# Both token tiles of an output group in one visit between two attention steps

## What was changed

A `cond` job of the loop now does both tiles of its group in one visit, so six groups have one entry in the table where they had two. The visits move to steps 67, 86, 91, 98, 115 and 119. The bookkeeping for a first tile that neither takes nor hands over the bank goes. The matmuls and their operands are the same.

```diff
...
-                66: ("cond", 0, 0), 68: ("cond", 0, 1), 71: ("qk", 3, 0, 0), 73: ("qk", 3, 0, 1), 75: ("qk", 3, 1, 0), 77: ("qk", 3, 1, 1),
-                80: ("norm", 3), 82: ("ffn", 0), 84: ("cond", 1, 0), 86: ("cond", 1, 1), 90: ("cond", 2, 0), 92: ("cond", 2, 1),
-                94: ("ffn", 1), 97: ("cond", 3, 0), 99: ("cond", 3, 1), 102: ("ffn", 2), 107: ("ffn", 3),
-                114: ("cond", 4, 0), 115: ("cond", 4, 1), 118: ("cond", 5, 0), 120: ("cond", 5, 1), 122: ("ffn", 4)}
...
+                67: ("cond", 0), 71: ("qk", 3, 0, 0), 73: ("qk", 3, 0, 1), 75: ("qk", 3, 1, 0), 77: ("qk", 3, 1, 1),
+                80: ("norm", 3), 82: ("ffn", 0), 86: ("cond", 1), 91: ("cond", 2),
+                94: ("ffn", 1), 98: ("cond", 3), 102: ("ffn", 2), 107: ("ffn", 3),
+                115: ("cond", 4), 119: ("cond", 5), 122: ("ffn", 4)}
...
-                if g in spare_at and not (spare_at[g][0] == "cond" and spare_at[g][2] == 0):
+                if g in spare_at:
                     empty_spare(spare_at[g])
                 if g % KT == KT - 1:
                     normalise(g // KT)
...
-                elif not (kind == "cond" and name[2] == 1):
+                else:
                     pe.wait_ge(spare_free, n)
...
-                    ins = cond_rows(bank[:, name[2] * H:(name[2] + 1) * H], name[1], name[2])
-                    if name[2] == 0:
-                        return
+                    for t in range(2):
+                        ins = cond_rows(bank[:, t * H:(t + 1) * H], name[1], t)
...
```

More of the change, by code:

```diff
@@ L99, in adaln_ffn_program @@
                 45: ("qk", 2, 1, 1), 48: ("norm", 2), 50: ("skip", 0), 53: ("skip", 1), 64: ("ffnT",),
-                66: ("cond", 0, 0), 68: ("cond", 0, 1), 71: ("qk", 3, 0, 0), 73: ("qk", 3, 0, 1), 75: ("qk", 3, 1, 0), 77: ("qk", 3, 1, 1),
-                80: ("norm", 3), 82: ("ffn", 0), 84: ("cond", 1, 0), 86: ("cond", 1, 1), 90: ("cond", 2, 0), 92: ("cond", 2, 1),
-                94: ("ffn", 1), 97: ("cond", 3, 0), 99: ("cond", 3, 1), 102: ("ffn", 2), 107: ("ffn", 3),
-                114: ("cond", 4, 0), 115: ("cond", 4, 1), 118: ("cond", 5, 0), 120: ("cond", 5, 1), 122: ("ffn", 4)}
-    fills = [name for g, name in sorted(spare_at.items()) if not (name[0] == "cond" and name[2] == 0)]
+                67: ("cond", 0), 71: ("qk", 3, 0, 0), 73: ("qk", 3, 0, 1), 75: ("qk", 3, 1, 0), 77: ("qk", 3, 1, 1),
+                80: ("norm", 3), 82: ("ffn", 0), 86: ("cond", 1), 91: ("cond", 2),
+                94: ("ffn", 1), 98: ("cond", 3), 102: ("ffn", 2), 107: ("ffn", 3),
+                115: ("cond", 4), 119: ("cond", 5), 122: ("ffn", 4)}
+    fills = [name for g, name in sorted(spare_at.items())]
     spare = {name: n for n, name in enumerate(fills)}
[L106 to L109, removed]
+    AFTER = [u for u in range(U) if ("cond", u) not in spare]
     LATE_FFN = [u for u in range(U) if ("ffn", u) not in spare and u not in AFTER]
@@ L838, in quantise @@
                     ins.then_inc(bank_read, 1)
-                    dve.wait_ge(bank_read, spare["cond", u, 1] + 1)
+                    dve.wait_ge(bank_read, spare["cond", u] + 1)
                 else:
```

## What the kernel has to compute

```
...
        x = x * s1[:, None, :]
...
        x = (x - mu) * jax.lax.rsqrt(var + EPS_IN)
...
        attn = jnp.einsum('bhqd,bhkd->bhqk', q, k) * scale
        attn = jax.nn.softmax(attn, axis=-1)
        out = jnp.einsum('bhqk,bhkd->bhqd', attn, v).transpose(0, 2, 1, 3).reshape(B, S, H)
        out = jnp.einsum('bsh,oh->bso', out, w_weight) * w_dc[:, None, :]
        skip = jnp.einsum('bsh,oh->bso', skip, u_weight) * u_dc[:, None, :]
        return out + skip
...
        x_q = mxfp4_pseudo_quant(x, delta_act)
        w_q = mxfp4_pseudo_quant(weight, delta_w.reshape(-1, 1))
        return jnp.einsum('bsd,od->bso', x_q, w_q) + bias
...
    x = x + _L0_ffn_ref(_L0_cond_ref(x, ...), ...)
```

## Baseline

| | |
|---|---|
| time, median of 3 runs | 374.79 us (374.32 to 375.76) |
| profiled execution: time; span | 375.95 us; 374.2 us |
| busy share of the span | TensorE 88%, ScalarE 69%, VectorE 51%, GpSimd 15% |
| chain that ended last | TensorE 74%, VectorE 14%, ScalarE 4% |
| groups of one visit: first and last | `cond` of group 0 at step 66; `ffn` of group 4 at step 122 |

### Profiler output for the unedited kernel

The page is one execution under the profiler, slowest core; times in us unless marked ns, Lnnn a source line. Parts: engine busy times, 40 slices in busy tenths (PEclk is TensorE's granted clock), DMA queues, the critical chain, the costliest instruction groups (busy, mean ns, idle before and its releaser), DMA issues.

```text
span 374.2 us, 5297 instructions
## 1 busy us (share of the span) xinstructions
PE 328.6 (88%) x1984; PEld 130.2 (35%) x1984; DVE 189.7 (51%) x465; ACT 258.6 (69%) x296; POOL 55.4 (15%) x54
## 2 busy tenths in 40 slices
PE   0599299999289999999998999998999999999944
PEld 0446123232023443323322422343344332443632
DVE  1848822849846322426285273344454543345493
ACT  2546289688449876878899586887678799687200
POOL 4206300107000000220400022200202200022020
PEclk9999669999779999999999999999999999999976
DMA  7706862000670540017307100270047010001002
GB/s 220 243 0 123 197 155 92 1 2 2 42 228 14 134 92 2 0 39 188 115 0 192 37 14 2 67 188 2 15 101 172 17 56 2 0 16 42 2 0 85
DMA packets 15541, 27.10 MB, mean 72 GB/s; under 512 B 7696, under 2 KB 9360, under 8 KB 15120
## 3 DMA queue, kind: packets, MB, share of 16 engines
q1 hardware_dynamic: 15120, 25.58, 26.9%
q10 hardware_dynamic: 192, 0.52, 0.8%
q0 software_dynamic: 192, 0.52, 0.7%
HBM read 6.96 MB, written 2.10 MB: 24 GB/s over the span
## 4 chain that ended last, share of the span: by engine, by line
PE 74%; DVE 14%; ACT 4%; SPq 3%; DMA 3%; issue 2%; DVEq 0%; ACTq 0%
PE ps L1155 31%; PE ps L1137 20%; PE ps L964 8%; PE ps L1000 4%; PE ps L1004 3%; SPq L299 3%; PE ps L1013 3%; DVE pv_scaled L821 2%; PE ps L982 2%; ACT probs L611 2%; DMA probs<-in_x_dram 2%; DVE pv_T L811 1%; PE ps L956 1%; PE ps L990 1%; DMA k_stack<-parts 1%
## 5 line engine op out<-in xcount | busy, mean ns | idle before, releaser
L611 ACT ACTIVATE probs<-ps 128x1024 f32<-128x1024 f32 x256 | 239.5, 1051 | 70.7 <-PE ps L1137 70.5
L1155 PE MATMUL ps<-probs,v_cur 128*32 128x512 f32 x1024 | 138.7, 615 | 4.1 <-DVE pv_T L811 3.8
L1137 PE MATMUL ps<-q_stack,k_stack 64*128 64x512 f32 x512 | 98.4, 460 | 7.6 <-DMA k_stack<-parts 7.1
L1137 PEld LDWEIGHTS ps<-q_stack,k_stack 64*128 64x128 f32 x512 | 41.2, 189 | 119.5 <-ACT probs L611 89.9
L1155 PEld LDWEIGHTS ps<-probs,v_cur 128*32 128x32 f32 x1024 | 20.5, 108 | 52.8 <-issue 38.1
L964 PE MATMUL ps<-xn_T,wqk_T 128*128 128x512 f32 x64 | 34.0, 663 | 1.7 <-ACT xn_T L547 1.7
L821 DVE TENSOR_TENSOR pv_scaled<-pv_T,pv_inverse 32x256 f32<-32x256 f32 x64 | 33.9, 529 | 1.2
L811 DVE STREAM_TRANSPOSE pv_T<-ps 128x512 f32<-128x512 f32 x16 | 11.4, 715 | 44.8 <-PE ps L1155 44.8
L492 POOL TENSOR_TENSOR squares<-parts 128x1024 bf16<-128x1024 f32 x6 | 11.4, 1895 | 92.6 <-DVE parts L866 92.6
L503 POOL TENSOR_TENSOR late<-ffn_tmp 128x512 f32<-128x512 f32 x7 | 8.9, 1275 | 106.2 <-DVE ffn_tmp L753 106.2
L866 DVE TENSOR_SCALAR parts<-ps,demod 128x512 fp32r<-128x512 f32 x12 | 8.9, 742 | 30.7 <-PE ps L964 28.3
(11 more groups left out here) (118 smaller groups left out, 218.3 us busy)
## 6 DMA issues: line engine op xcount, KB each, us to landing
q_stack<-parts SPq DMA_DIRECT2D x60, 128.0 KB, 2.8
k_stack<-parts SPq DMA_DIRECT2D x60, 128.0 KB, 3.0
x_res<-in_x_dram SPq DMA_DIRECT2D x3, 1024.0 KB, 5.0
out_dram<-late SPq DMA_DIRECT2D x8, 256.0 KB, 2.6
probs<-in_x_dram SPq DMA_DIRECT2D x2, 512.0 KB, 6.8
styles<-in_cond_dram SPq DMA_DIRECT2D x2, 256.0 KB, 5.8
q_stack<-parts ACTq DMA_DIRECT2D x4, 128.0 KB, 5.2
k_stack<-parts POOLq DMA_DIRECT2D x4, 128.0 KB, 5.8
```

Of the source, the lines that this page charges most:

```text
L611: nc.scalar.activation(probs[:, at:at + 2 * BANK], ps[:, bank:bank + 2, :].rearrange("p a n -> p (a n)"), ACT.Exp, scale=SCALE).then_inc(e ...
L1137: ins = nc.tensor.matmul(ps[:, 2 * (i % S_BUFS) + tile, :], k_stack[rows, a, h, kt * P:(kt + 1) * P], q_stack[rows, a, h, qh * BANK:(qh + ...
L1155: ins = nc.tensor.matmul(ps[j * HEAD_W:(j + 1) * HEAD_W, PV_BANK, :], v_cur[:, a, kt, j, :], probs[:, at:at + BANK], start=(kt == 0), stop ...
```

## Timing with the edit

Change in run time: +0.91%.

The kernel takes 378.67 us (median of 12 runs, 376.84 to 380.52), against 375.11 us (12 runs) for the kernel before: ratio 1.0091, 95% interval 1.0068 to 1.0113. That is 3.6 us slower, and 0.5 us beyond the range. The profiled execution took 379.26 us, its span is 377.5 us (374.2 before). Lines of `kernel.py` up to the spare jobs stand three lower than before (L1004 is L1001 now), those in the steps four (L1155 is L1151).

The account below looks back on a forecast made before the run. TensorE was taken to set the pace in the stretch that changes, with short stops for VectorE. The terms -1.4 - 1.0 + 3.5 + 0.3 = +1.4 us on 374.8 gave 376.2 us, range 374.0 to 378.2.

Parts of the forecast that it names:

- The main cause: Step 120's values wait while VectorE quantises group 5 (4.51 us) and transposes the chunk (0.64): a new stop of 3.5 us.
- two gains: No wait for the spare bank at step 67, -1.4 us; second tiles without a switch in six visits, about -1.0 us.
- losses elsewhere: Longer gaps between visits, in which ScalarE may come to limit TensorE: 0.3 us allowed.
- The failed step: The new stop at step 120 was charged +3.5 us in the sum, its length alone.
- The stop taken as unchanged: Group 1 stays at step 86 and keeps its stop; the sum has no term for it.
- The bad case: Neither gain arrives, ScalarE holds the pace ahead of step 67, the stop stays whole: 378.6 us; slower had chance 0.34.

## Review

### Why the prediction had the mechanism right and the time wrong

**The main cause was named.** VectorE takes its work in the order of the steps and empties the spare bank before it normalises. With group 5 done in step 119, the last of a chunk, its quantisation stands ahead of the transposition that frees the bank of the values, and TensorE stopped for 3.56 us (3.5 forecast). This stop, with the half clock behind it, is the main cause of the 3.6 us by which the kernel became slower. With that transposition alone put ahead of the quantisation, the kernel took 373.74 us, 4.9 us less than the changed kernel and 0.35% less than the one before (ratio 0.9965). With group 5 alone merged, in the kernel before, it took 379.69 us against 375.4.

**The gains came.** Beside the stop, the prediction counted two gains and a loss. At step 66 the kernel before waits 1.5 us for VectorE to empty the spare bank; a visit one step later was to save 1.4 us of that. The second tile of a merged visit runs without a switch from another kind of matmul: 1.0 us for six visits. For losses elsewhere it allowed 0.3 us, which leaves a gain of 2.1 us. In the runs the wait is gone, and the profile gained 1.67 us between steps 64 and 71, with the first merged visit in it. A merged visit takes 3.64 us (1.06 + 3 x 0.86) against twice 1.92, the 0.2 us that was counted. Outside the two stops and the half clock behind them, the two traces side by side show a gain of 2.18 us: 1.67 up to step 71, 0.13 up to step 88, and then 0.20, 0.03 and 0.15 up to steps 94, 107 and 120 (1.54 us of half clock taken out at step 88, the stop of 3.56 us at step 120). So the five later merges brought 0.51 us, losses elsewhere included.

**The failed step is the price of a stop.** The sum charged the stop its length and nothing more: "a new stop of 3.5 us". In the profile after it has a second part, since TensorE's granted clock fell to half (0.50, 1.2 GHz) behind it: scores of 0.66 us took 1.15 and 0.85, values of 1.00 us took 1.86, which is 0.49 + 0.86 + 0.19 = 1.54 us. With this term the forecast of 376.2 us becomes 377.7 us, still 1.0 us short of the 378.67 measured. The 4.9 us between the changed kernel and the one with the transposition ahead agree with the 3.4 us by which the stop shrank and these 1.5, though the profile of the changed kernel has a further loss at another stop, told below, which this sum leaves out.

The Trainium skill (page "TensorE: Matmul & The Clock Gate", section "HAM oscillation — how this bites in real kernels") tells of a kernel whose matmuls wait for a DMA between bursts, and each burst behind such a wait starts at half clock. The trace shows the like behind a wait for VectorE, by the 1.86 us against 1.00.

**The stop taken as unchanged was not.** The kernel before already stops at step 88, behind the visit of group 1, and the prediction left this out, as the group "keeps its stop". It did (1.90 us against 1.91), but in the profile after the clock fell behind this stop too: 0.40 + 0.86 + 0.28 = 1.54 us. With unused matmuls put into both stops, which stayed as long, the kernel took 375.90 us against 378.67, so half clock accounts for some 2.8 us of the timed runs; without it the forecast of 376.2 us is met within 0.3 us. With unused matmuls in step 120 alone the kernel took 377.86 us, 0.8 less, which the intervals don't separate from nothing. So the loss is shown for the two stops together, and its share behind each is read from single traces.

**What stays open.** The stop at step 88 stood idle in five of the profiles; half clock followed in two (the changed kernel, and the one with matmuls in the other stop) and not in three (the kernel before, the one with the transposition ahead, the one with group 5 alone merged). So it is not shown that the change causes the fall there. How often it comes in the timed runs was not measured, since only one execution of each kernel has a trace. The mean granted clock of a run does not tell: it is 0.954 in the profiles before and after alike, since the first was granted less at its end (0.73 over the last 19.2 us, against 0.90 over the last 18.5 us after) and the second less behind the two stops.

**The bad case was hit by another road.** The prediction's strongest way to slower gave 378.6 us, for lost gains and the stop alone. The time came out there by chance: the gains were made, and half clock cost more than they brought.

### What to carry to other kernels

When work moves onto a step that also hands back a resource, look at the queue of the engine that does both: the longer job put first sets the wait, and taking the short hand-over out and ahead (here one transposition of 0.7 us) was worth 4.9 us with the same merged visits. Price a stop of TensorE at its length plus the steps that may run at half clock behind it, and look for the granted clock in the windows behind stops that the kernel already has.

### What the runs showed of the hardware that was not expected

A stop of 3.56 us of TensorE was followed by half clock in both profiles that have it idle, at a loss of 1.54 us in the changed kernel (values 1.86 us for 1.00) and 1.55 us in the kernel before with group 5 alone merged; with 2.47 us of unused matmuls in it, 1.26 us of idle time were left and the clock stayed at 1.00. A stop of 1.9 us was followed by half clock in two of five profiles.

The executions of one kernel differ by more than the forecast's whole sum, and the granted clock explains only part of it. Among the 12 runs of the changed kernel the two with a mean clock of 0.945 have the longest spans (378.4 and 378.8 us), and the two with 0.963 have 375.7 us; but the shortest, 375.1 us, has 0.959, and in the 25 runs of the kernel before the clock gives no such order (372.8 to 374.4 us at 0.954, 372.3 to 374.7 us at 0.959). The half clock at the end of the program varies too. The two last `ffn` jobs after the loop took 2.74 us each in the profile before; after, the second ran at the faster rate, in TensorE's timeline:

```profile
367.03 2.74 PE L1010 MATMUL ps<-ffn_w,late 128*128 128x256 bf16 x12 [0.69 <-ACT late L617]
...
371.63 1.49 PE L1010 MATMUL ps<-ffn_w,late 128*128 128x256 bf16 x12 [0.69 <-ACT late L617]
```

The difference of 4.08 us at step 122 shrinks to 3.3 at the end, though nothing in that part of the program was changed. Of the 1.25 us that the second job saved not all arrive: the last addition (L847) then waits 2.21 us for a store to memory.
